# Attention row maxima from six of nine part products, two heads side by side in the TensorE array

### What does this kernel compute?

```python
# fifth sublayer: pages of 32 keys
pages = jnp.arange(T) // PAGE_SIZE
allowed = pages[None, :] <= pages[:, None]
scores = jnp.einsum('bqhd,bkhd->bhqk', q, k) * scale
scores = jnp.where(allowed[None, None], scores, jnp.finfo(scores.dtype).min)
attn = jax.nn.softmax(scores, axis=-1)
out = jnp.einsum('bhqk,bkhd->bqhd', attn, v).reshape(B, T, E)
return out @ wo
...
# seventh sublayer: causal
scores = jnp.einsum('bhqd,bhkd->bhqk', Q, K) / math.sqrt(d_k)
scores = jnp.where(causal, scores, -jnp.inf)
probs = jax.nn.softmax(scores, axis=-1)
attn = jnp.einsum('bhqk,bhkv->bhqv', probs, V)
return jnp.einsum('bhsv,hdv->bsd', attn, WO)
```

### What does the change do?

The row scores of groups 1 to 3 use only six of the nine part products (the first query part with three key parts, the second with two, the third with one), on 48 rows instead of 72. Two heads lie side by side, one on rows 0 to 47 and one on rows 64 to 111 of buffers of their own (`q_row`, `k_row`, two of each); their two matmuls are issued one after the other, once the banks of both are free. These buffers are filled by twelve more DMAs for each group and half, on the same SyncE queue. Group 0 keeps its 72 rows. The key scores are made as before, but their operands are now waited for where the key work begins. The queue loads a group's operands at other points, the order list is made with another model of the waits, and the parts lie in DRAM in another order. The maxima only set the shift inside the exponential.

```diff
--- before.py
+++ after.py
@@ -898,14 +898,18 @@
 STEPS = [(g, half) for g in range(NGROUPS - 1) for half in (0, 1)] + [(NGROUPS - 1, 1), (NGROUPS - 1, 0)]
-TURN_AFTER = 5
+LANES, LANE_ROWS = 2, P // 2
+LANE_HEADS = HG // LANES
+LANE = LANE_HEADS * GRP
+PAIR_ROWS = PARTS * (PARTS + 1) // 2 * HD_
+ROW_BUFS = 2
...
     if half == 0:
-        return [(i, h, 0) for i in reversed(range(HALF_TILES)) for h in range(HG)]
-    return [(i, h + x, lo) for i in reversed(range(HALF_TILES, NTB)) for h in range(0, HG, 2) for lo in (0, GRP) for x in (0, 1)]
+        return [(i, h + LANE_HEADS * lane, 0) for i in reversed(range(HALF_TILES)) for h in range(LANE_HEADS) for lane in range(LANES)]
+    return [(i, h + LANE_HEADS * lane, lo) for i in reversed(range(HALF_TILES, NTB)) for h in range(LANE_HEADS) for lo in (0, GRP) for lane in range(LANES)]
@@ -926,12 +930,10 @@
     for n, (_, half) in enumerate(STEPS):
-        units = [("row", n, u) for u in range(len(ROW_UNITS[half]))]
-        for k in range(LINKS):
-            if n:
-                units.insert(2 * k, ("link", n - 1, k))
+        units = [("row", n, pair) for pair in range(len(ROW_UNITS[half]) // LANES)]
         if n:
-            units.insert(LINKS + TURN_AFTER, ("turn", n - 1, 0))
+            links = [("link", n - 1, k) for k in range(LINKS)]
+            units = links[0:2] + units[0:1] + links[2:4] + units[1:2] + [("turn", n - 1, 0)] + units[2:]
         row_items += units
@@ -951,13 +953,16 @@
                 ready = max(ready, split_done)
-            elif u == 0 and STEPS[n][0] >= BUFS:
-                ready = max(ready, keys_done.get(2 * (STEPS[n][0] - BUFS) + 1, NEVER) + 7000)
+            else:
+                ready = ring[1 - len(RING_BANKS)]
+                if u == 0 and STEPS[n][0] >= 2:
+                    ready = max(ready, rows_set[2 * STEPS[n][0] - 3] + 9000)
             choices.append((ready, dve - ROWS_FIRST, "row"))
...
             if n in rows_set and TILES_BEFORE[n] + t < added + 4:
-                choices.append((max(exp_done[-2], rows_set[n]), act, "key"))
+                loaded = keys_done[2 * (STEPS[n][0] - BUFS) + 1] + 9000 if t == 0 and STEPS[n][0] >= BUFS else 0.0
+                choices.append((max(exp_done[-2], rows_set[n], loaded), act, "key"))
         if values:
@@ -975,10 +980,12 @@
             else:
-                i, _, lo = ROW_UNITS[STEPS[n][1]][u]
+                i, _, lo = ROW_UNITS[STEPS[n][1]][LANES * u]
                 w = min(GRP, (i + 1) * P - lo)
-                pe += w * 0.42 + 40
+                pe += (w * 0.42 + 40) * (LANES if STEPS[n][0] == 0 else 1)
                 dve = max(dve, pe + DELAY) + w * 1.05 + 120
+                ring.append(dve)
+                dve += w * 1.05 + 120
             ring.append(dve)
@@ -1028,7 +1035,7 @@
-    dst = bass.AP(dram.tensor, (half * HD_ * PARTS + part) * HEADS * GRP, [[GRP, HEADS], [PARTS * HEADS * GRP, HD_], [1, GRP]])
+    dst = bass.AP(dram.tensor, (half * PARTS + part) * HD_ * HEADS * GRP, [[GRP, HEADS], [HEADS * GRP, HD_], [1, GRP]])
     return eng.dma_start(dst, src)
@@ -1039,8 +1046,23 @@
         eng.dma_start(k_buf[i * rows:(i + 1) * rows, cols], src).then_inc(sem, 16)
-        src = bass.AP(dram_q.tensor, first + i * HEADS * GRP, [[PARTS * HEADS * GRP, HD_], [0, PARTS], [1, HG * GRP]])
+        src = bass.AP(dram_q.tensor, first + i * HD_ * HEADS * GRP, [[0, PARTS], [HEADS * GRP, HD_], [1, HG * GRP]])
         eng.dma_start(q_buf[i * rows:(i + 1) * rows, cols], src).then_inc(sem, 16)
+
+
+def load_lanes(eng, g, half, dram_q, dram_k, q_row, k_row, sem):
+
+    first = half * PARTS * HD_ * HEADS * GRP + g * HG * GRP
+    cols = slice(half * LANE, (half + 1) * LANE)
+    for lane in range(LANES):
+        at = lane * LANE_ROWS
+        for i in range(PARTS):
+            n = PARTS - i
+            src = bass.AP(dram_k.tensor, first + lane * LANE, [[HEADS * GRP, n * HD_], [1, LANE]])
+            eng.dma_start(k_row[at:at + n * HD_, cols], src).then_inc(sem, 16)
+            src = bass.AP(dram_q.tensor, first + i * HD_ * HEADS * GRP + lane * LANE, [[0, n], [HEADS * GRP, HD_], [1, LANE]])
+            eng.dma_start(q_row[at:at + n * HD_, cols], src).then_inc(sem, 16)
+            at += n * HD_
...
@@ -1233,6 +1260,16 @@
                 eng.dma_start(rows, grp(src, half).unsqueeze(1).to_broadcast([PAGES, HG, GRP])).then_inc(self.c.loaded[2 * n], 16)
+
+    def load_lanes(self, eng, g, half):
+
+        n = g % ROW_BUFS
+        load_lanes(eng, g, half, self.c.dram_q, self.c.dram_k, self.q_row[n], self.k_row[n], self.c.lanes_loaded[2 * n + half])
+
+    def wait_lanes(self, eng, g, half):
+
+        n = 2 * (g % ROW_BUFS) + half
+        eng.wait_ge(self.c.lanes_loaded[n], self.lane_base[n] + self.LANE_LOADS * len(range(2 - g % ROW_BUFS, g + 1, ROW_BUFS)))
@@ -1271,9 +1308,10 @@
         if what in ("row", "turn", "finish"):
-            bank = RING_BANKS[len(slot_of) % len(RING_BANKS)]
-            slot_of[what, n, u] = (bank, last_user.get(bank))
-            last_user[bank] = (what, n, u)
+            for x in (LANES * u, LANES * u + 1) if what == "row" else (u,):
+                bank = RING_BANKS[len(slot_of) % len(RING_BANKS)]
+                slot_of[what, n, x] = (bank, last_user.get(bank))
+                last_user[bank] = (what, n, x)
     names = ("key_scores row_scores max_ready exp_ready values_added half_copied sums_turned normalised "
@@ -1295,22 +1333,25 @@
             ops.second_half(sp)
-            ops.load(sp, 1, 0)
+            ops.load_lanes(sp, 1, 0)
             for n, (g, half) in enumerate(STEPS):
...
                 if n == 0:
+                    ops.load_lanes(sp, 1, 1)
+                    ops.load(sp, 1, 0)
+                    ops.constant_rows(sp)
                     ops.load(sp, 1, 1)
-                    ops.constant_rows(sp)
-                if n == 1:
-                    for side in (0, 1):
-                        ops.load(sp, 2, side)
-                if n % 2 == 1 and n >= 3 and g - 1 + BUFS < NGROUPS:
-                    sp.wait_ge(s_ks, 2 * TILES_BEFORE[n - 1])
-                    for side in (1, 0):
-                        ops.load(sp, g - 1 + BUFS, side)
+                if n % 2 == 1 and g + 2 < NGROUPS:
+                    sides = (0, 1) if g + 3 < NGROUPS else (1, 0)
+                    for side in sides:
+                        ops.load_lanes(sp, g + 2, side)
+                    if g + 2 >= BUFS:
+                        sp.wait_ge(s_ks, 2 * TILES_BEFORE[2 * (g + 2 - BUFS) + 2])
+                    for side in sides:
+                        ops.load(sp, g + 2, side)
@@ -1339,18 +1380,25 @@
-            def row(n, u):
+            def row(n, pair):
                 g, half = STEPS[n]
-                i, h, lo = ROW_UNITS[half][u]
-                if u == 0:
-                    ops.wait(pe, g, half)
+                if pair == 0:
+                    arrived = ops.wait_lanes if g else ops.wait
+                    arrived(pe, g, half)
                     if half == 1:
-                        ops.wait(pe, g, 0)
-                bank = bank_free("row", n, u)
-                at, hi = half * HG * GRP + h * GRP + i % HALF_TILES * P, min((i + 1) * P, lo + GRP)
-                keys = lo // GRP * HG * GRP + h * GRP
-                nc.tensor.matmul(c.bank(bank)[:, 0:hi - lo], q_buf[g % BUFS][0:PROD_ROWS, at:at + P],
-                                 k_buf[g % BUFS][0:PROD_ROWS, keys:keys + hi - lo], start=True, stop=True).then_inc(s_rs, 1)
+                        arrived(pe, g, 0)
+                banks = [bank_free("row", n, LANES * pair + lane) for lane in range(LANES)]
+                for lane, bank in enumerate(banks):
+                    i, h, lo = ROW_UNITS[half][LANES * pair + lane]
+                    w = min((i + 1) * P, lo + GRP) - lo
+                    if g == 0:
+                        at, keys, rows = half * HG * GRP + h * GRP + i % HALF_TILES * P, lo // GRP * HG * GRP + h * GRP, slice(0, PROD_ROWS)
+                        queries, scored = q_buf[0], k_buf[0]
+                    else:
+                        at, keys = half * LANE + h % LANE_HEADS * GRP + i % HALF_TILES * P, lo // GRP * LANE + h % LANE_HEADS * GRP
+                        rows = slice(lane * LANE_ROWS, lane * LANE_ROWS + PAIR_ROWS)
+                        queries, scored = ops.q_row[g % ROW_BUFS], ops.k_row[g % ROW_BUFS]
+                    nc.tensor.matmul(c.bank(bank)[:, 0:w], queries[rows, at:at + P], scored[rows, keys:keys + w], start=True, stop=True).then_inc(s_rs, 1)
@@ -1364,6 +1412,9 @@
                     pe.wait_ge(s_rows[n % 2], 16 * PARTS * (n // 2 + 1))
+                    ops.wait(pe, g, half)
+                    if half == 1:
+                        ops.wait(pe, g, 0)
                 if unit >= 2:
@@ -1429,7 +1480,11 @@
         def _(dve):
-            def row(n, u):
+            def row(n, pair):
+                for lane in range(LANES):
+                    maximum(n, LANES * pair + lane)
+
```

(14 more changed lines are left out.)

### Where does the old version spend its time?

How to read it: one execution, slowest core, us unless ns; L and a number is a source line. 1 busy time by engine, 2 the same in 40 slices (tenths; PEclk the granted TensorE clock), 3 DMA queues, 4 the chain that set the end, 5 groups by cost and what they waited for, 6 DMA issues and landing times. The chain is left out here.

```text
span 1321.3 us, 15066 instructions; the slowest of 8 cores (1304.4 to 1321.3 us)
## 1 busy us (share of the span) xinstructions
PE 1021.6 (77%) x4857; PEld 497.1 (38%) x4857; DVE 826.7 (63%) x2076; ACT 494.2 (37%) x716; POOL 305.7 (23%) x208
## 2 busy tenths in 40 slices
PE   4957477777666768867858999699975999956987
PEld 2212123223425443434522333466751244332336
DVE  4799898987677562734657895421246787446514
ACT  4735132332310233343321567433332355531343
POOL 0068498886000530420050000000001000020000
PEclk9667679989758787878966899699985688875558
DMA  2245456663400000001152110000034110001000
GB/s 78 103 159 150 120 156 188 199 189 112 158 0 34 2 1 0 0 2 45 69 162 70 43 33 2 9 0 1 1 129 113 38 37 2 2 1 49 1 1 4
DMA packets 26542, 81.44 MB, mean 62 GB/s; under 512 B 5705, under 2 KB 11337, under 8 KB 25625
## 3 DMA queue, kind: packets, MB, share of 16 engines
q1 hardware_dynamic: 25937, 80.15, 20.3%
q10 hardware_dynamic: 528, 0.34, 0.1%
HBM read 74.58 MB, written 3.93 MB: 59 GB/s over the span
## 5 line engine op out<-in xcount | busy, mean ns | idle before, releaser
L662 DVE TENSOR_TENSOR_SCAN scratch<-psum,scratch 128x1024 f32<-128x1024 f32 x64 | 145.0, 2280 | 3.2 <-POOL scratch L583 2.8
L528 ACT ACTIVATE psum<-weights,small 128x1024 f32<-128x1024 f32 x64 | 71.5, 1118 | 166.1 <-DVE scratch L662 166.1
L1416 ACT ACTIVATE scratch<-psum 128x1024 f32<-128x1024 f32 (+1 forms) x96 | 88.5, 953 | 102.1 <-PE psum L1373 65.7
L2331 DVE SCALAR_TENSOR_TENSOR x_stream<-psum,expert_weights,x_stream 128x128 f32<-128x128 f32 x192 | 54.1, 344 | 98.1 <-PE psum L2243 86.3
L405 PE MATMUL psum<-products,constants 128*128 128x512 f32 x176 | 100.8, 709 | 18.1 <-DVE products L670 18.1
L2243 PEld LDWEIGHTS psum<-weights,scratch 128*128 128x128 f32 x832 | 100.7, 194 | 20.6 <-issue 14.0
L2243 PE MATMUL psum<-weights,scratch 128*128 128x128 f32 x832 | 105.0, 280 | 1.6 <-DVE expert_weights L2164 0.5
L1442 DVE TENSOR_REDUCE small<-psum 128x1 f32<-128x512 f32 x128 | 84.8, 686 | 23.7 <-PE psum L1352 22.8
L1352 PE MATMUL psum<-weights 72*128 72x512 bf16 (+3 forms) x192 | 68.5, 415 | 32.9 <-DMA weights<-q_parts 15.9
L2288 ACT ACTIVATE scratch<-psum,weights 128x512 f32<-128x512 f32 x80 | 55.0, 688 | 88.0 <-PE psum L2228 88.0
L2228 PE MATMUL psum<-scratch,weights 128*128 128x512 f32 (+1 forms) x192 | 76.5, 547 | 3.9 <-ACTq L2274 2.2
(11 more groups left out here) (381 smaller groups left out, 1907.6 us busy)
## 6 DMA issues: line engine op xcount, KB each, us to landing
normed<-bc_rows SPq DMA_DIRECT2D x43, 512.0 KB, 5.0
normed_again<-bc_rows SPq DMA_DIRECT2D x31, 512.0 KB, 4.9
normed_t<-bc_rows SPq DMA_DIRECT2D x10, 512.0 KB, 5.9
weights<-in_retention SPq DMA_DIRECT2D x1, 5066.5 KB, 15.7
weights<-in_wide_experts SPq DMA_DIRECT2D x1, 4193.0 KB, 13.5
weights<-in_gated_layer SPq DMA_DIRECT2D x1, 3868.5 KB, 12.6
weights<-k_parts SPq DMA_DIRECT2D x24, 96.0 KB
weights<-q_parts SPq DMA_DIRECT2D x24, 96.0 KB
```

The source lines that it names most:

```text
L528: nc.scalar.activation(decay[m % 2], delta[b][:, k, :], ACT.Exp, scale=neg_a[:, k, n:n + 1]).then_inc(s_dec, 1)
L662: nc.vector.tensor_tensor_scan(state[:, m % DEPTH, :], decay[m % 2], inp[:, m % DEPTH, :], 0.0, ALU.mult, ALU.add).then_inc(s_st, 1)
L1416: nc.scalar.activation(room_of(n, t)[:, 2 * pair:2 * pair + 2, 0:w], c.psum[:, first:first + 2, 0:w], ACT.Exp, scale=SCORE_SCALE).then_inc ...
```

### How fast was the old version?

| what | value |
|---|---|
| time, median of 3 (lowest to highest) | 1318.67 us (1311.99 to 1318.71) |
| the profiled execution's own time | 1323.03 us |
| its span on the slowest core | 1321.3 us (cores 1304.4 to 1321.3) |
| PE / PEld / DVE / ACT busy over the span | 77% / 38% / 63% / 37% |
| row matmuls, PE MATMUL L1352, both attentions | 384, busy 68.5 + 58.3 us |
| key matmuls on operands of group 0 and 3, L1373 | 192, busy 57.1 us |
| VectorE maxima, TENSOR_REDUCE L1442 | 128, busy 84.8 us, 686 ns each |
| VectorE maxima with mask, L1448 | 128 + 128, busy 57.0 + 67.3 us |
| the first attention, and the second, on core 7 | about 690 to 840 us, about 1005 to 1168 us |

### What did the forecast say?

TensorE was taken as nearly always busy in the two attentions, with VectorE close behind in the first. Savings of 14 us less 4 us of costs gave 10 us, hence 1309 us, range 1294 to 1324.

### What happened to the run time?

The kernel now needs 7.1% more time.

The changed kernel took 1408.83 us (median; 1406.89 to 1410.81) against 1318.69 us for the kernel before in the same session: a ratio of 1.071, 95% interval 1.0684 to 1.0736, so 90 us slower. The forecast was 1309 us, faster.

What follows compares the result with a forecast made beforehand.

Steps and rivals of the forecast that it cites:

- the worst case of 1330 us: Both attentions: bank ring and late maxima stall VectorE 0.2 us in each of 96 pairs, keys 3 us twice; slower, chance 0.16.
- the overlap: Row matmuls of groups 1 to 3: a pair's second matmul vanishes, saving 6 us in the first attention, 8 us in the second.
- Late maxima: SyncE queue before step 2's maxima: 36 issues end near 748 us, keys began at 751 us; nearly fits, priced at nothing.
- The thinner bank ring: Row phases: a pair waits for two of three banks, leaving VectorE one result in hand instead of two; 2 us an attention.

### Why was the prediction wrong?

The forecast was 1309 us, 10 us faster; it is 1408.83 us, 90 us slower. The range of 1294 to 1324 us missed, and so did the worst case of 1330 us. That worst case was also added up wrong: 0.2 us in each of 96 pairs and 3 us twice, in each of two attentions, are 50 us, and less the 14 us of the overlap that gives some 1355 us, not 1330.

**The main cause: the order list, which the prediction left out of its sum.** The change also alters the rough model by which the list of TensorE's work is made: among other rules, a row unit counts as ready later, since a pair needs two banks, and a pair counts as one matmul of TensorE's time. The resulting list spreads the rows less well among the keys: at steps 3 and 5 of an attention the keys of the step before run out and 16 row matmuls stand with no key between, where the old list never has more than 6 from the first keys of step 1 on. And only 14 row matmuls instead of 27 stand between the turned maxima of step 2 and the first keys of that step. Put alone on the kernel before, this list took it to 1369.31 us (ratio 1.0388, 1.0347 to 1.0428), 51 us slower, with no other part of the change. Taken alone out of the changed kernel, it brought that from a ratio of 1.071 to one of 1.0271 (1.0225 to 1.0316), 58 us. The step that failed is the sum itself, which had no term for the list. Which of the altered rules of the list's model does it was not run, nor was a list that differs only in these 16 rows.

**How 51 to 58 us come of the same instructions in another order.** VectorE's maxima kept their busy time, but the idle time before them grew from 62.7 to 142.3 us, and with the list alone to 101.8 us. In the trace of the kernel before with the new list alone the two engines wait for each other in turn: while keys run with few rows between (731 to 757.8 us), TensorE is full and VectorE is busy for 17.81 of 26.80 us; while rows run alone (757.8 to 769 us), VectorE is busy for 9.94 of 11.20 us and TensorE for 7.71. The old list mixes the two: from 780 to 800 us of the kernel before TensorE is busy for 19.53 and VectorE for 18.68 of 20 us.

The clock takes its part. Over the row phases of the two attentions the granted clock was 0.87 and 0.75 before, 0.78 and 0.75 with the list alone, and 0.72 and 0.70 in the changed kernel. The trace of the list alone shows a key pair of 512 columns at 1.04 us right behind such waits and at 0.60 us elsewhere. The Trainium skill, page "TensorE: Matmul & The Clock Gate", Part 1, says that activity releases a throttle that is the default state; these rows agree; a stretch told below, at half clock for 36 us though busy by the profile, does not plainly fit it.

In the row phases the list alone raised TensorE's idle time from 10.0 to 31.5 us and its busy time, at partly lower clock and with 1400 matmuls in the stretches instead of 1364, from 231.0 to 253.8 us. In the changed kernel busy time is the same 253.8 us, and idle time is 70.5 us. So of its 83 us in these phases some 60 are TensorE standing still.

**Late maxima: the times were right, the conclusion was not.** The prediction counted 36 load issues ahead of the maxima of step 2, until 748 us, and found that this nearly fits, at no cost. The issues ended at 748.6 us. But the small DMAs then landed up to 6.7 us after their issue instead of 1.7 us, behind the loads just issued, and TensorE stood still 5.98 us there, and 22 us in all four such places. With the loads spread the ratio fell from 1.071 to 1.0506 (1.0406 to 1.0607), about 27 us (13 to 41 us by the two intervals). The step that failed is "the keys of that step began at 751 us", with "that nearly fits, so nothing for it": the landing time was left out, and the slack until 751 us belonged to the old list. With the old list put back alone and the queue as full as in the change, the same wait was 0.51 us, and such waits together 6.2 us. The two causes are therefore not a plain sum.

**The overlap of the pairs: right as a mechanism, without a gain to show.** The prediction said that the second matmul of a pair, 0.20 us at 512 columns, vanishes if the two run at once. They do: two take 0.39 us, as one did. But with the loads spread and the old list, the kernel with pairs (1.0148, 1.0064 to 1.0232) is not told apart from the one that issues the same 48-row matmuls singly (1.0234, 1.0175 to 1.0294). The difference is 11 us, from 2 us against the pairs to 25 us for them, so the 14 us that the prediction put here are neither shown nor excluded. VectorE has the same maxima to take, and was busy for 18.68 of 20 us from 780 to 800 us of the kernel before; that this swallows the gain is argued, not shown. The Trainium skill, page "Trainium Kernel Development and Optimization", Best practices, says that tiling TensorE speeds up compute but not the emptying of PSUM; busy times of 826.7 us before and 832.9 us after on VectorE agree.

**The thinner bank ring: no cost resolved.** The prediction took off 2 us an attention for a pair's wait for two of three banks, and made 0.2 us a pair, with late maxima, its strongest rival. With each matmul waiting for its own bank only, the changed kernel stayed at a ratio of 1.0654 (1.0562 to 1.0745) against 1.071, and VectorE's idle time at 141.1 against 142.3 us. That is shown for the new list only. With the old list the joint wait was not altered by itself: spreading the loads and separate waits together took the ratio from 1.0271 (1.0225 to 1.0316) to 1.0148 (1.0064 to 1.0232), 16 us; how they divide was not run.

**What is left.** With the old list and spread loads the changed kernel is still 1.5% slower (1.0148, 1.0064 to 1.0232), some 20 us. The new order of the parts in DRAM, alone on the kernel before, measured 1.0074 (1.0017 to 1.0132), and TensorE's waits for the first operands of the two attentions are 7 to 10 us longer with it. The loads as spread still hold up the maxima of step 1 in the first attention, a stop of 0.86 to 6.87 us over the eight cores, where the kernel before has 0.54 to 0.83 us. The twelve added loads for each group and half, issued in the kernel before behind its own, measured 1.0056 (0.9985 to 1.0128), not resolved from zero. Together these could hold most of the rest; that they do is not shown. The prediction had none of them.

### What carries over to other kernels?

An order list made from a model is part of the kernel: where a diff touches the model, write both lists out and compare them before pricing any other term. Count the longest run of work for one engine with none of the other kind between, here 16 rows against 6, and how much independent work stands between the start of a long wait and its first user, here 14 against 27. Both counts could be had from the diff's own functions; the lists alone were worth 51 us. A small transfer that everything waits for must not stand behind bulk loads of its own queue: count the issues ahead of it, and add its landing behind what they still move. And where TensorE shares the work with a VectorE that is busy for 18.68 of 20 us, do not count on the whole of what TensorE saves: here the gain could not be told from nothing.

### What did the runs show of the hardware that was not expected?

- A DMA of 4 KB landed 1.7 us after its issue in the kernel before (median of three), and up to 6.7 us after it behind 36 loads whose issue had just ended.
- Two bf16 matmuls of 48 rows, one on rows 0 to 47 and one on rows 64 to 111, took 0.39 us at full and 0.61 us at half clock together.
- In the changed kernel with the old list, spread loads and its 48-row matmuls issued singly, a stretch of the second attention had TensorE at a granted clock of 0.50 for 36 us (1076 to 1112 us) although it was busy throughout by the profile; step 3 took 35.6 us there against 22.8 us before. These are two of its six windows:

```profile
1076.00:1082.00 6.00, 6.00 (x20) 0.80 (x18) 2.99 (x8) 2.05 (x2) 0.00 (x0) 0.50 0.10 29
...
1106.00:1112.00 6.00, 6.00 (x30) 2.08 (x27) 3.63 (x14) 3.82 (x5) 0.40 (x1) 0.50 0.00 0
```

Busy time is the union of overlapping matmul times, so this does not say that the array was full; why the clock stayed low there is open.
